# High and low halves of the attention values side by side in one matmul

**Profiler page.** The page is one execution under the profiler, slowest core; times in us unless marked ns, Lnnn a source line. Parts: engine busy times, 40 slices in busy tenths (PEclk is TensorE's granted clock), DMA queues, the critical chain, the costliest instruction groups (busy, mean ns, idle before and its releaser), DMA issues.

```text
span 1260.0 us, 27356 instructions
## 1 busy us (share of the span) xinstructions
PE 1168.3 (93%) x8062; PEld 1112.9 (88%) x8062; DVE 986.7 (78%) x2574; ACT 486.0 (39%) x988; POOL 559.8 (44%) x1009
## 2 busy tenths in 40 slices
PE   7789999999999999999999993899998989999997
PEld 6689989999899999999999992898898988989887
DVE  4758878788778788788787654798989888898986
ACT  2334434434343343343443332543434434354341
POOL 3324333443334343343334332555564747465564
PEclk8689989999999999999999996999999999999999
DMA  5000000000000000000000002202032120203000
GB/s 148 1 1 1 2 1 0 1 1 0 1 0 0 1 0 0 1 0 0 1 1 0 1 2 83 89 22 90 25 86 66 58 86 25 86 25 98 13 24 24
DMA packets 38842, 33.58 MB, mean 27 GB/s; under 512 B 12195, under 2 KB 34419, under 8 KB 38771
## 3 DMA queue, kind: packets, MB, share of 16 engines
q1 hardware_dynamic: 38771, 32.86, 8.6%
HBM read 23.83 MB, written 9.02 MB: 26 GB/s over the span
## 4 chain that ended last, share of the span: by engine, by line
PE 51%; DVE 27%; issue 11%; POOL 3%; ACT 3%; DVEq 2%; DMA 1%; SPq 1%; ACTq 0%; POOLq 0%
PE ps L1217 18%; PE ps L1146 16%; PE ps L1357 9%; PE ps L1086 5%; DVE x2s L975 3%; DVE h_lo L1053 3%; DVE xn L747 3%; DVE yb L965 3%; DVE h_hi L1046 2%; PE ps L1151 2%; POOL rs L515 2%; ACT PT_hi L596 1%; DVE PT_lo L873 1%; DVE w_lo L916 1%; DVE zs L832 1%
## 5 line engine op out<-in xcount | busy, mean ns | idle before, releaser
L1217 PE MATMUL ps<-V_hi,PT_hi 128*128 (+5 forms) x648 | 188.3, 291 | 0.0
L1217 PE MATMUL ps<-V_lo,PT_hi 128*128 (+5 forms) x648 | 186.2, 287 | 0.0
L1217 PE MATMUL ps<-V_hi,PT_lo 128*128 (+5 forms) x648 | 185.8, 287 | 0.0
L658 ACT ACTIVATE gel<-ps,b_cur 128x384 f32<-128x384 f32 (+1 forms) x192 | 106.6, 564 | 204.6 <-PE ps L1146 141.9
L1357 PE MATMUL ps<-w_hi,h_hi 128*128 (+3 forms) x576 | 175.0, 304 | 3.4
L569 ACT ACTIVATE probs<-ps,smax 128x1101 f32<-128x1101 f32 (+1 forms) x72 | 85.0, 1180 | 212.5 <-DVE smax L807 212.5
L1357 PE MATMUL ps<-w_lo,h_hi 128*128 (+3 forms) x576 | 162.4, 282 | 0.0
L1357 PE MATMUL ps<-w_hi,h_lo 128*128 (+3 forms) x576 | 162.3, 282 | 0.0
L1146 PE MATMUL ps<-xT_hi,G_hi 128*128 (+3 forms) x432 | 149.8, 347 | 1.3 <-DVE G_lo L792 1.3
L1146 PE MATMUL ps<-xT_lo,G_hi 128*128 (+3 forms) x432 | 143.5, 332 | 0.0
L1146 PE MATMUL ps<-xT_hi,G_lo 128*128 (+3 forms) x432 | 143.3, 332 | 0.0
(11 more groups left out here) (182 smaller groups left out, 3035.1 us busy)
## 6 DMA issues: line engine op xcount, KB each, us to landing
w_raw<-in_L_ffn_W SPq DMA_DIRECT2D x32, 512.0 KB, 5.3
out<-ob SPq DMA_DIRECT2D x64, 128.0 KB, 1.7
b_raw<-in_L_ffn_b SPq DMA_DIRECT2D x16, 128.0 KB, 4.6
img<-in_x SPq DMA_DIRECT2D x2, 784.0 KB, 5.3
posb<-in_L_tok_pos SPq DMA_DIRECT2D x1, 1024.0 KB, 8.9
Z<-in_txt SPq DMA_DIRECT2D x1, 616.0 KB
out<-ob SPq DMA_DIRECT2D x8, 77.0 KB
wq_sb<-in_L_attn_Wq SPq DMA_DIRECT2D x1, 256.0 KB, 6.2
```

What stands on the lines that cost most here:

```text
L658: act.activation(gel[:, f % 4, 0:w], ps[:, f % 4, 0:w], ACT.Gelu, bias=b1_cur[:, f:f + 1]).then_inc(gelu_done, 1)
L1217: m = pe.matmul(ps[0:r, OB, 0:D], PT[0:kr, kt, 0:r], v_at(V, b, kt, kr), start=(n == 0), stop=(n == 3 * NT - 1))
```

**Starting point.**

| what | value |
|---|---|
| median of 3 runs | 1264.29 us (1257.73 to 1264.83) |
| span of the profiled execution | 1260.0 us |
| TensorE matmul busy over the span | 1168.3 us (93%) |
| VectorE busy | 986.7 us (78%) |
| ScalarE busy | 486.0 us (39%) |
| GpSimd busy | 559.8 us (44%) |
| 350 to 450 us: TensorE, VectorE busy | 98.27 and 80.03 of 100 us |
| attend matmuls (line 1217) | 3 groups of 648, mean 287 to 291 ns |
| granted TensorE clock 430.0 to 435.2 us | 0.67 |
| granted TensorE clock 440 to 445 us | 1.00 |

**Task.**

```python
h = concatenate([patches @ W.T + b + pos, txt], axis=1)      # (8, 1101, 256)
x = layernorm(h)
q, k, v = x @ Wq.T + bq, x @ Wk.T + bk, x @ Wv.T + bv
mask = ((q[:, :, 0] != 0) & (k[:, :, 0] != 0))[:, :, None]
scores = where(mask, einsum('bid,bjd->bij', q, k) / sqrt(256), -1e9)
prob = where(mask, softmax(scores, axis=-1), 0.0)
h = h + einsum('bij,bjd->bid', prob, v) @ Wo.T + bo
h = h + ffn(layernorm(h))                                    # two experts an image, gelu, layer norm
```

**Modification.** The two tiles of high and low halves of the values become one tile `V` with the halves next to each other. The high half of the probabilities multiplies both in one matmul of 512 columns, which fill the whole of bank `OB`; the low half multiplies the high values alone, into the first 256 columns. `finish` adds the two halves of the bank: one pass for columns 256 to 511 with the residual, a wait, and a second pass for columns 0 to 255.

```diff
-        V_hi = sb("V_hi", [P, 2 * NT, D], F32R, ph)
-        V_lo = sb("V_lo", [P, 2 * NT, D], F32R, ph)
+        V = sb("V", [P, 2 * NT, 2, D], F32R, ph)
...
-        def v_at(V, b, t, r):
-            return V[0:r, bass.ds((b % 2) * NT + t, 1), :].rearrange("p o d -> p (o d)")
+        def v_at(b, t, r, lo=0, n=1):
+
+
+            return V[0:r, bass.ds((b % 2) * NT + t, 1), lo:lo + n, :].rearrange("p o a d -> p (o a d)")
...
                 dve.wait_ge(o_ready, t + 1)
+                dve.scalar_tensor_tensor(out=zs[0:r, T % 2, :], in0=ps[0:r, OB, D:2 * D], scalar=smax[0:r, j, 5:6],
+                                         in1=z_at(t, r), op0=ALU.mult, op1=ALU.add).then_inc(o_half, 1)
+                dve.wait_ge(o_half, t + 1)
                 dve.scalar_tensor_tensor(out=zs[0:r, T % 2, :], in0=ps[0:r, OB, 0:D], scalar=smax[0:r, j, 5:6],
-                                         in1=z_at(t, r), op0=ALU.mult, op1=ALU.add).then_inc(o_done, 1)
+                                         in1=zs[0:r, T % 2, :], op0=ALU.mult, op1=ALU.add).then_inc(o_done, 1)
...
-                        for PT, V in ((PT_hi, V_hi), (PT_hi, V_lo), (PT_lo, V_hi)):
-                            m = pe.matmul(ps[0:r, OB, 0:D], PT[0:kr, kt, 0:r], v_at(V, b, kt, kr),
-                                          start=(n == 0), stop=(n == 3 * NT - 1))
+                        for PT, both in ((PT_hi, 2), (PT_lo, 1)):
+                            m = pe.matmul(ps[0:r, OB, 0:both * D], PT[0:kr, kt, 0:r], v_at(b, kt, kr, 0, both),
+                                          start=(n == 0), stop=(n == 2 * NT - 1))
                             n += 1
```

More of the change, by code:

```diff
@@ L233, in build @@
         rs_done = sem("rs_done")
+        o_half = sem("o_half")
         o_done = sem("o_done")
@@ L556, in split_v @@
                 wait_apart(act, v_f, b * NT + c * TC + j + 1)
-                act.activation(v_at(V_hi, b, c * TC + j, r), vf[0:r, j % 2, 0:D], ACT.Copy).then_inc(v_hi, 1)
+                act.activation(v_at(b, c * TC + j, r), vf[0:r, j % 2, 0:D], ACT.Copy).then_inc(v_hi, 1)
             def split_g(b, c):
@@ L781, in low_v @@
                 dve.wait_ge(v_hi, t + 1)
-                dve.tensor_tensor(v_at(V_lo, b, c * TC + j, r), vf[0:r, j % 2, 0:D], v_at(V_hi, b, c * TC + j, r).bitcast(F32),
+                dve.tensor_tensor(v_at(b, c * TC + j, r, 1), vf[0:r, j % 2, 0:D], v_at(b, c * TC + j, r).bitcast(F32),
                                   ALU.subtract).then_inc(v_lo, 1)
```

**Estimate beforehand.** TensorE was taken to set the pace in the attention stage, with VectorE's added passes hidden except in two places. 1264 - 7 + 11 + 6 = 1274 us; predicted 1273 us, range 1260 to 1287 us, chance 0.53 for within 1%.

**After the run.** New time over old: 1.0072, so slower.

The kernel after takes 1270.15 us (median of 12 runs, 1266.73 to 1273.15), against 1261.02 us (12 runs, 1255.92 to 1264.83) for the kernel before on the same chip. The ratio is 1.0072, with a 95% interval of 1.0055 to 1.009: 9.1 us slower. The change takes out 648 matmuls, and the kernel got slower.

What follows compares the result with a forecast made beforehand.

Steps and rivals of the forecast that it cites:

- The saving on TensorE: Attend matmuls: a 512-column matmul takes 0.229 us in place of 0.240, 0.011 us for each of 648, 7 us gained.
- The wait of the query matmuls: Second half of the query matmuls waits for the transposed input's low half; VectorE's first-tile pass adds 21 x 0.51 = 11 us.
- comes straight on top: Claim that the first token tile's added pass lengthens the existing query wait by its whole 0.51 us in 21 chunks.
- The turn of the image loop: Second and third tiles' passes lie ahead of the turn in VectorE's queue; TensorE's wait grows up to 1.0 us, 7 turns, 6 us.
- the clock: Longer waits could draw out the reduced granted clock (0.67 for 5 us) or bring it to query waits; fills the range's upper end.
- The way to the other side: VectorE's slack takes in the added passes, its PSUM waits shrinking as much; the 7 us saved come through, 1257 us.

**Why the prediction was right, and which of its terms were not.**

**The main cause.** The added VectorE pass costs more than the wide matmuls save. With the wide matmuls alone, and the columns of the second half never added, the kernel took 1255.07 us against 1260.56 us, 6.2 us less by the ratio. With the second pass alone and the old matmuls it took 1275.26 us, 14.0 us more. The whole change is 9.1 us slower, 1270.15 against 1261.02 us. The forecast of 1273 us, most likely within 1%, gave the right direction and a range that holds the time.

**The saving on TensorE (forecast 7 us) was right in mechanism and size.** No column of work goes away, only one start in three: a pair takes 0.347 us where three matmuls took 0.360 us. With the wide matmuls alone the kernel was 6.2 us faster (3.3 to 9.0), which holds the 7. In the trace of the change the saving came through in part only: the 65 attends off the turns took 3.2 us less together, against 4.4 us less with the wide matmuls alone. Part of what is lacking is a wait that only the kernel with both edits shows: seven attends, each of the first token tile in an image's last chunk, waited for a low half of the probabilities and took 3.36 to 3.44 us, against 3.28 to 3.30 us with the wide matmuls alone. In the last image nothing was gained, as most of its attends took 3.38 us before and after.

**The wait of the query matmuls (forecast 11 us) is the term that was most mis-sized; it measured 4.0 us.** The second half of the query matmuls does wait for the low half of the transposed input behind VectorE's pass, in every chunk, as forecast. The failed step is that the pass "comes straight on top". It was taken at its 0.51 us from start to start, and the row of the copy behind it was not read. That copy took 0.67 us instead of 0.28 us in 21 of 21 chunks, since it stood behind GpSimd's passes over the next image's residual. The added pass filled the time the copy had lost: 0.52 us more work, and 0.23 us in place of 0.59 us from the copy's start to the next instruction's, which left the gap between the two halves of the query matmuls 0.18 us longer (0.64 against 0.46 us). A pass added for the first tile alone cost 4.4 us (1.5 to 7.4), and a second one there 8.6 us more (13.0 in all), its wait growing by the full 0.52 us in each of 21 chunks, 10.9 us by the trace. The Trainium skill, page "SBUF — State Buffer", section "Who interferes with whom", says that VectorE in a two-port mode, which a `copy` can enter, and GpSimd exclude each other for a whole instruction, and that a VectorE instruction outside such a mode with at most one input in SBUF doesn't contend. The trace agrees on both: the copies ended 0.15 us behind GpSimd, while the pass out of PSUM, which reads one tile in SBUF, took 0.47 us beside the same GpSimd passes.

**The turn of the image loop (forecast 6 us) came to 6.0 us, by other parts.** There are 6 turns, not 7, as the last image stands outside the loop. The wait in each grew by 0.53 us, not 1.0 us, which is 3.2 us. That is the delay of one pass, not of two: two passes added for the third token tile alone made it 1.07 us longer. The second tile's pass didn't reach the turn; its delay sits in the wait that the forecast lacked (below). Of the other 2.8 us, 2.4 us are longer attends after the wait, by the granted clock. In the change it was 0.50 from 433.2 to 436.3 us, behind a wait of 1.81 us, and 1.00 before and after, and an attend there takes 4.8 us in place of 3.4 us. With two passes put just ahead of the turn and nothing else changed, the waits grew by 6.4 us, the turns by 10.8 us and the kernel by 12.5 us (7.7 to 17.3). The clock's part isn't firm: in the four kernels whose turns waited no longer than 1.53 us, one profile each, the same six turns with their attends took 65.3 to 70.9 us, and the kernel before is the 70.9. The forecast had named the clock, for its upper end, but not put it into the sum.

**A wait that the forecast lacked: 2.7 us.** In each image's last chunk VectorE's pass for the second tile delays the first low half of the third tile's probabilities, and the next image's value matmuls wait for the bank that this frees. The last token tile has 77 rows, so TensorE turns its exponentials in 0.56 us instead of 0.90 us and comes to these matmuls sooner; the slack that hides the pass in the other two chunks isn't there. From the end of the second attend to the third the kernel after takes 6.21 us in place of 5.83 us, in 7 chunks. That the second tile's pass is the one to blame is read from the traces: with the pass doubled for every tile and the old matmuls the stretch took 6.10 us, and with passes added for the first tile or for an image's last tile alone 5.82 to 5.83 us; no run added it for the second tile alone.

**The way to the other side** was that VectorE's slack takes in the passes. It did for the second and third tiles of the first two chunks of an image (6.2 us from the second attend to the third in both kernels), and not in the places above.

**The sum.** Forecast: -7 + 11 + 6 = +10 us. By the traces: -3.2 in the attends off the turns, +4.0 at the query wait, +2.7 at the values wait, +6.0 at the turns, 9.5 us, against 9.1 us measured; the very last attend is taken up below, and what else is left of the profiles' difference, 1.4 us in the stage and -2.1 us around it, is not accounted for. Three terms that were too large, too small or missing evened out: the total was nearer than its parts, and that is luck. The forecast also started from 1264 us, the median of 3 runs, where 12 runs gave 1261.02 us. The very last attend, to the next matmul, took 8.3 us against 5.7 us. Inside that stretch TensorE waits for VectorE's first work behind the stage, 2.40 us before and 2.92 us in the change; it is 2.40 us too with the wide matmuls alone, 2.92 us with the second pass alone and 3.44 us with two added passes for the last tile of an image. So 0.5 us more belongs to the change and is missing from the 9.5 us. The other 2.1 us are the attend itself, 5.4 us in place of 3.3 us: in five of the seven profiles it took 4.9 to 5.8 us, with a granted clock of 0.50 in a stretch of 3.4 to 6.8 us that falls on it at least in part, and in two, the kernel before among them, 3.3 to 3.4 us at 1.00. One of the five is the kernel with the wide matmuls alone, the fastest of all, and one has the old matmuls with two passes added for the first tile; that part isn't put down to the change.

**What to carry to other kernels.**

Joining two matmuls that share a weight saves only what a start costs beyond its columns, here 0.013 us; weigh that against the passes needed to put the result together, above all where another engine's queue already ends the waits. Before pricing an added instruction at its full length, read the durations of its neighbours: one that is longer than its like (0.67 against 0.28 us for the same copy) is waiting inside, and added work ahead of it may be partly free, once. A wait that sits where TensorE already stands idle can cost more than its length, when the granted clock falls behind it.

**What the runs showed of the hardware.**

- At half clock the wide matmul saves nothing: a pair started every 0.64 us in the change, and the three matmuls of before every 0.64 us (430.83, 431.47 and 432.11 us in the timeline of the kernel before). At full clock it was 0.347 against 0.360 us, so what a start costs beyond its columns shows only there. The Trainium skill, page "TensorE: Matmul & The Clock Gate", section "Back-to-back issue gap", has the same form for a single matmul of N columns taken by itself: N/1.2 GHz cold and N/2.4 GHz plus 2.5 ns warm. The cold half agrees (3 x 256 columns at 1.2 GHz are 0.640 us). Warm, it does not hold here: each matmul with a weight load of its own took 0.120 us for 256 columns, 0.013 us over 256/2.4 GHz.
- The same VectorE copy of 128x256 values took 0.28 us or 0.67 us, by whether GpSimd was in a pass of its own when it was due.
- VectorE's first instruction behind the turn of the loop came 2.8 to 2.9 us after the last one ahead of it, in both kernels; work put ahead of the turn moved with it and was not taken in.
